# Three PSUM banks for 21 single-bank users, masks in quadrants, and a packed last down tile

### What does this kernel compute?

```python
c_q = _layernorm(x @ W_d_q.T + b_d_q, q_norm_g, q_norm_b)          # 256 -> 85
q_n, q_r = split(heads(c_q @ W_u_q.T + b_u_q)); q_r = _rotary(q_r)
c_kv = x @ W_d_kv.T + b_d_kv                                        # 256 -> 128 + 8
kv_n = _layernorm(c_kv[..., :128], kv_norm_g, kv_norm_b); k_r = _rotary(c_kv[..., 128:])
k_n, v = split(heads(kv_n @ W_u_kv.T + b_u_kv))
scores = where(causal, einsum('bhqd,bhkd->bhqk', q_full, k_full) / 4, -inf)
y = einsum('bhqk,bhkd->bhqd', softmax(scores), v)
x = _layernorm(x + y @ W_o.T + b_o)
hdn = silu((x @ gate_w.T) * gate_s) * ((x @ up_w.T) * up_s)         # 704 units
x = _layernorm(x + (hdn @ down_w.T) * down_s)
```

### What does the change do?

`y_bank` becomes a third single bank; the two halves of y are users of their own. With 21 users on three banks every user keeps the same bank in all slots. The mask of a score group is put in by four 64x64 matmuls instead of two of 128x128; the two that cross halves read a copy of the mask with its halves exchanged, loaded by two more transfers. The maxima of both query halves are transposed in one. In the last down tile, 64 units wide, the low part of the activations goes to partitions 64 to 127 of the high part's tile (VectorE does it, GpSimd did), and the weights are loaded twice, so one matmul of 128 rows takes the place of two of 64. The orders of all five engines are laid out anew; for TensorE the steady order is given in full.

```diff
+G_BANKS = 3
+SINGLES = [("down", 0), ("x1T", 3), ("mT1", 2), ("v", 1), ("gu0", 3), ("gu1", 3), ("gu2", 3), ("y0", 2), ("gu3", 3),
+           ("y1", 2), ("ytok0", 2), ("ytok1", 2), ("gu4", 3), ("latT", 0), ("ynT", 2), ("wo", 2), ("mT0", 1),
+           ("kr", 0), ("gu5", 3), ("kn", 0), ("q", 0)]
+PAIRS = [("t1", 2), ("t2", 2), ("t3", 2), ("t4", 2), ("t5", 2), ("s0", 1), ("s1", 1), ("s2", 1), ("s3", 1),
+         ("s4", 1), ("s5", 1), ("t0", 1)]
...
+        mask_across = sb("mask_across", [P, PER, P], BF16)
...
-        mx = sb("mx", [P, OCTS, TT, HALF])
-        neg_mT = sb("neg_mT", [HALF, OCTS, T], F32R)
+        mx = sb("mx", [P, OCTS, HALF, TT])
+        neg_mT = sb("neg_mT", [TT * HALF, OCTS, P], F32R)
...
-        y_bank = bank("y_bank")
         f_bank = bank("f_bank")
-        g_bank = [bank(f"g_bank{i}") for i in range(2)]
+        g_bank = [bank(f"g_bank{i}") for i in range(G_BANKS)]
...
-            return bank_at(g_bank, SINGLES, name, odd)
+            return g_bank[place(SINGLES, name) % G_BANKS]
...
+            for a in range(HALVES):
+                sp.dma_start(mask_across[BASE * a:BASE * (a + 1), :, :],
+                             maskb[BASE * (1 - a):BASE * (2 - a), 1:, :]).then_inc(ld_score, 16)
...
                 for a in range(HALVES):
                     view = o[:, a, :].rearrange("p (h k) -> p h k", k=w)[:, :, w - P:w]
-                    pe.matmul(view, identb_s[:, :], maskb_s[:, 0:pairs, :], start=True, stop=False, skip_group_check=True)
+                    for c in range(HALVES):
+                        rows, src = slice(BASE * c, BASE * (c + 1)), slice(BASE * (c ^ a), BASE * (c ^ a) + BASE)
+                        pe.matmul(view[rows], identb_s[src, src], (mask_across[src, 0:pairs, :] if a else maskb_s[src, 0:pairs, :]),
+                                  start=True, stop=False, skip_group_check=True)
...
-                for i in range(TT):
-                    mm = pe.transpose(g[0:HALF, i * P:(i + 1) * P], mx[:, o, i, :], identf_s[:, :])
-                mm.then_inc(mT_pe[o], 1)
+                pe.transpose(g[0:TT * HALF, 0:P], flat(mx[:, o, :, :]), identf_s[:, :]).then_inc(mT_pe[o], 1)
...
-                    after(pe, yraw_out[1 - q // 2], n if q else before)
-                o, vo = y_bank[:, :].rearrange("p (a t) -> p a t", a=2)[:, q % 2, :], v_ones[odd]
+                    bank_free(pe, t, count, SINGLES, f"y{q // 2}", G_BANKS)
+                o, vo = shared(f"y{q // 2}", odd)[:, :].rearrange("p (a t) -> p a t", a=2)[:, q % 2, :], v_ones[odd]
...
+                    else:
+                        mm = pe.matmul(o, h_h[:, j % 3, rows], wdn_h[:, j, :], start=False, stop=exact,
+                                       skip_group_check=True)
...
+            def last_hidden_lo(n):
+                j = FT - 1
+                dve.wait_ge(h_hi[j], n)
+                dve.tensor_tensor(h_h[LAST:P, j % 3, :], gu[0:LAST, j % 3, :], h_h[0:LAST, j % 3, :],
+                                  ALU.subtract).then_inc(h_lo[j], 1)
```

More of the change, by code:

```diff
@@ L232, in layer_program, with bank_free @@
         read_out.update({f"t{i}": p_exp[i] for i in range(GROUPS)})
-        def bank_free(pe, t, count, users, name):
-            i, back = place(users, name) - 2, 0
+        def bank_free(pe, t, count, users, name, banks=2):
+            i, back = place(users, name) - banks, 0
             while True:
@@ L245, in bank_free @@
                     return
-                i -= 2
+                i -= banks
         def three(pe, o, wh, wl, mh, ml, first, last, **kw):
@@ L378, in slot @@
                     store(t - 5, count(5))
+                if live(t, 1):
+                    rotated_key_rows(count(1), count(3), 1 - par)
+                    key_rows(count(1), count(3), 1 - par)
+                if live(t, 2):
+                    max_rows(count(2), par, 1)
+                if live(t, 1):
+                    query_rows(count(1), count(3), 1 - par, 0)
+                    query_rows(count(1), count(3), 1 - par, 1)
             run_slots(sp, slot, 0, 5, BATCH + 5)
@@ L397, in down @@
                     pe.wait_ge(wd_lo, 1)
-                bank_free(pe, t, count, SINGLES, "down")
+                bank_free(pe, t, count, SINGLES, "down", G_BANKS)
                 o = shared("down", odd)
@@ L410, in lat_transpose @@
                 pe.wait_ge(latn_out, n)
-                bank_free(pe, t, count, SINGLES, "latT")
+                bank_free(pe, t, count, SINGLES, "latT", G_BANKS)
                 transposes(shared("latT", odd), latn).then_inc(latT_pe, 1)
@@ L417, in queries @@
                 pe.wait_ge(latT_lo, n)
-                bank_free(pe, t, count, SINGLES, "q")
+                bank_free(pe, t, count, SINGLES, "q", G_BANKS)
                 o = shared("q", odd)
@@ L429, in rotated_keys @@
                 pe.wait_ge(latT_lo, n)
-                bank_free(pe, t, count, SINGLES, "kr")
+                bank_free(pe, t, count, SINGLES, "kr", G_BANKS)
                 o = shared("kr", odd)
@@ L438, in keys @@
                 pe.wait_ge(latT_lo, n)
-                bank_free(pe, t, count, SINGLES, "kn")
+                bank_free(pe, t, count, SINGLES, "kn", G_BANKS)
                 three(pe, shared("kn", odd)[:, 0:T], wkv_h[:, 0:P], wkv_l[:, 0:P], latT_h[:, 1, :], latT_l[:, 1, :],
@@ L446, in values @@
                 pe.wait_ge(latT_lo, n)
-                bank_free(pe, t, count, SINGLES, "v")
+                bank_free(pe, t, count, SINGLES, "v", G_BANKS)
                 o = shared("v", odd)
@@ L501, in scores_t, with pv @@
                 mm.then_inc(t_pe[i], 1)
-            def pv(n, before, odd, q):
+            def pv(t, count, n, odd, q):
                 if q == 0:
@@ L522, in to_tokens @@
                     pe.wait_ge(yraw_out[half], n)
-                bank_free(pe, t, count, SINGLES, f"ytok{i}")
+                bank_free(pe, t, count, SINGLES, f"ytok{i}", G_BANKS)
                 o = shared(f"ytok{i}", odd)
@@ L531, in y_transpose @@
                     pe.wait_ge(ytok_out[i], n)
-                bank_free(pe, t, count, SINGLES, "ynT")
+                bank_free(pe, t, count, SINGLES, "ynT", G_BANKS)
                 transposes(shared("ynT", odd), y_nat).then_inc(ynT_pe, 1)
@@ L538, in out_proj @@
                 pe.wait_ge(yT_lo, n)
-                bank_free(pe, t, count, SINGLES, "wo")
+                bank_free(pe, t, count, SINGLES, "wo", G_BANKS)
                 o = shared("wo", odd)
@@ L549, in x1_transpose @@
                 pe.wait_ge(x1_out, n)
-                bank_free(pe, t, count, SINGLES, "x1T")
+                bank_free(pe, t, count, SINGLES, "x1T", G_BANKS)
                 transposes(shared("x1T", odd), x1[odd]).then_inc(x1T_pe, 1)
@@ L555, in gate_up @@
                     pe.wait_ge(x1T_lo, n)
-                bank_free(pe, t, count, SINGLES, f"gu{j}")
+                bank_free(pe, t, count, SINGLES, f"gu{j}", G_BANKS)
                 o, cols = shared(f"gu{j}", odd), slice(j * P, (j + 1) * P)
@@ L567, in ff_down @@
                     after(pe, h_sum, before)
-                u = units(j)
                 for i in range(TT):
[L570 to L573, removed]
+                    rows, o = slice(i * P, (i + 1) * P), f_bank[:, i * D:(i + 1) * D]
+                    if j < FT - 1:
+                        mm = three(pe, o, h_h[:, j % 3, rows], h_l[:, j % 3, rows], wdn_h[:, j, :],
+                                   None if exact else wdn_l[:, j, :], j == 0 and i == 0, False, skip_group_check=True)
+                    else:
+                        mm = pe.matmul(o, h_h[:, j % 3, rows], wdn_h[:, j, :], start=False, stop=exact,
+                                       skip_group_check=True)
+                        if not exact:
+                            mm = pe.matmul(o, h_h[0:LAST, j % 3, rows], wdn_l[0:LAST, j, :], start=False, stop=True,
+                                           skip_group_check=True)
                 mm.then_inc(dn_pe[j], 1)
@@ L613, in slot @@
                     down(t, count, count(0), par)
-                if live(t, 4):
-                    ff_down(count(4), count(5), 4, exact)
+                if in_slot(t, 0):
+                    bias_products()
+                if live(t, 3):
+                    x1_transpose(t, count, count(3), 1 - par)
+                if live(t, 2):
+                    max_transpose(t, count, count(2), par, 1)
+                    scores_t(t, count, count(2), par, 1)
+                if in_slot(t, 0):
+                    v_bias_transpose()
@@ L616, in slot @@
+                if live(t, 2):
+                    scores_t(t, count, count(2), par, 2)
                 if live(t, 1):
-                    rotated_keys(t, count, count(1), 1 - par)
+                    values(t, count, count(1), 1 - par)
                 if live(t, 4):
                     ff_down(count(4), count(5), 5, exact)
-                if live(t, 1):
-                    values(t, count, count(1), 1 - par)
                 if live(t, 3):
```

(145 more changed lines are left out.)

122 lines of the change are left out of this document (25 added, 97 removed).

### What did one profiled run look like?

One profiled execution on the slowest core, in us unless ns is written; L12 is line 12 of the kernel. 1 busy time (PEld: TensorE's weight loads), 2 busy tenths in 40 slices (PEclk: granted clock), 3 DMA queues, 4 the chain that ended last, 5 costly groups with the idle time before them and its releaser, 6 DMA issues.

```text
span 529.7 us, 12825 instructions
## 1 busy us (share of the span) xinstructions
PE 472.9 (89%) x4353; PEld 381.1 (72%) x4384; DVE 357.2 (67%) x772; ACT 336.3 (63%) x632; POOL 298.8 (56%) x461
## 2 busy tenths in 40 slices
PE   2387869999999999999999999999999999989571
PEld 2265557787878787878788787878787877767461
DVE  3487444959686877868686958596868776754341
ACT  2534545677767777786868686767677776655342
POOL 4541423575656666566758475656566665555344
PEclk9999887999999999999999999999999999997977
DMA  8242332041414142322323141414041322200000
GB/s 261 104 119 69 93 85 81 22 133 51 126 37 125 37 119 63 95 86 71 109 64 116 40 139 40 139 40 126 34 125 33 99 61 78 86 21 21 21 13 28
DMA packets 40880, 42.51 MB, mean 80 GB/s; under 512 B 4240, under 2 KB 38160, under 8 KB 40848
## 3 DMA queue, kind: packets, MB, share of 16 engines
q1 hardware_dynamic: 40848, 42.08, 26.5%
HBM read 12.44 MB, written 4.19 MB: 31 GB/s over the span
## 4 chain that ended last, share of the span: by engine, by line
PE 82%; DVE 5%; ACT 4%; issue 3%; DMA 2%; POOL 1%; SPq 1%; ACTq 0%; POOLq 0%; DVEq 0%
PE g_bank L252 34%; PE f_bank L252 10%; PE pair_bank L474 8%; PE pair_bank L499 7%; PE y_bank L512 6%; PE pair_bank L465 5%; PE g_bank L390 4%; PE y_bank L516 3%; DMA probs<-in_wu 2%; PE g_bank L526 2%; PE g_bank L484 2%; DVE mx L1056 1%; ACT neg_mT L711 1%; ACT probs L793 0%; DVE gu L1097 0%
## 5 line engine op out<-in xcount | busy, mean ns | idle before, releaser
L1056 DVE TENSOR_REDUCE mx<-pair_bank 128x4 f32<-128x1024 f32 (+1 forms) x96 | 117.0, 1221 | 16.3 <-PE pair_bank L474 14.1
L1201 POOL TENSOR_TENSOR h_l<-gu,h_h 128x256 fp32r<-128x256 f32 x96 | 69.5, 731 | 101.7 <-ACT h_h L711 101.7
L793 ACT ACTIVATE probs<-pair_bank 128x1024 f32<-128x1024 f32 x96 | 98.5, 1026 | 21.2 <-PE pair_bank L499 21.1
L1193 POOL TENSOR_SCALAR_AFFINE_SELECT probs<-probs 128x512 f32<-128x512 f32 (+1 forms) x96 | 74.9, 789 | 29.0 <-ACT probs L793 28.7
L820 ACT ACTIVATE th<-g_bank,half_gs 128x256 f32<-128x256 f32 x96 | 45.5, 474 | 48.5 <-PE g_bank L252 48.5
L1093 DVE SCALAR_TENSOR_TENSOR gu<-th,g_bank 128x256 f32<-128x256 f32 x96 | 40.1, 418 | 39.0 <-ACT th L820 36.7
L252 PE MATMUL g_bank<-x1T_h,wg_h 128*128 128x256 f32 x192 | 57.5, 321 | 4.8 <-DVE gu L1097 2.2
L252 PE MATMUL f_bank<-wdn_h,h_h 128*128 128x256 f32 x192 | 57.5, 322 | 0.6 <-POOL h_l L1201 0.6
L474 PEld LDWEIGHTS pair_bank<-k_stack,q_stack 63*128 63x128 f32 x512 | 36.3, 188 | 27.7 <-issue 27.7
L474 PE MATMUL pair_bank<-k_stack,q_stack 63*128 63x256 f32 (+1 forms) x512 | 54.0, 310 | 0.0
L252 PE MATMUL g_bank<-x1T_l,wg_h 128*128 128x256 f32 x192 | 50.6, 285 | 0.0
(11 more groups left out here) (158 smaller groups left out, 1161.5 us busy)
## 6 DMA issues: line engine op xcount, KB each, us to landing
q_stack<-q_h SPq DMA_DIRECT2D x64, 128.0 KB, 2.1
k_stack<-kr_hl SPq DMA_DIRECT2D x48, 128.0 KB, 2.4
xT_raw<-in_xT SPq DMA_DIRECT2D x16, 256.0 KB, 2.6
k_stack<-kn_h SPq DMA_DIRECT2D x32, 128.0 KB, 2.4
q_stack<-q_l SPq DMA_DIRECT2D x32, 128.0 KB, 2.1
xb<-in_x SPq DMA_DIRECT2D x16, 256.0 KB, 2.8
out<-x SPq DMA_DIRECT2D x16, 256.0 KB, 2.2
k_stack<-kn_l SPq DMA_DIRECT2D x16, 128.0 KB, 2.5
```

The source lines that it names most:

```text
L793: nc.scalar.activation(flat(probs_of(i)), flat(pair(f"t{i}", odd)[:, :, :]), ACT.Exp, scale=DH ** -0.5).then_inc(p_exp[i], 1)
L1056: dve.tensor_reduce(row[:, :, j1:j1 + pairs], pair(f"s{i}", odd)[:, :, :].rearrange("p a (j k) -> p a j k", j=pairs), AX.X, ALU.max).then_ ...
L1193: masked = pool.affine_select(out=v, in_=v, compare_op=ALU.is_ge, fill=0.0, base=0, pattern=[[0, v.shape[1]], [1, P]], channel_multiplier=-1)
L1201: pool.tensor_tensor(h_l[0:u, j % 3, :], gu[0:u, j % 3, :], h_h[0:u, j % 3, :], ALU.subtract).then_inc(h_lo[j], 1)
```

### How fast was the old version?

| | |
|---|---|
| median of 3 runs | 533.32 us (530.71 to 533.71) |
| profiled execution | 531.85 us, span 529.7 us |
| mean granted TensorE clock | 0.968 of full speed |
| TensorE busy | 472.9 us, 89% |
| VectorE, ScalarE, GpSimd busy | 357.2, 336.3, 298.8 us (67%, 63%, 56%) |
| chain of waits that ended last | PE 82%, DVE 5%, ACT 4%, issue 3%, DMA 2% |
| DMA | 42.51 MB, mean 80 GB/s |

### Faster or slower?

The kernel now needs 7.1% less time.

| | before | after |
|---|---|---|
| median | 533.52 us (530.71 to 535.33, 4 runs) | 492.75 us (491.36 to 493.72, 4 runs) |
| ratio | | 0.929, 95% interval 0.9233 to 0.9348 |
| span of the profiled execution | 529.7 us | 492.0 us |
| TensorE busy | 472.9 us, 89% | 435.8 us, 89% |
| VectorE busy | 357.2 us, 67% | 356.5 us, 72% |

What follows compares the result with a forecast made beforehand. TensorE was taken to bound the kernel's middle: 0.43 + 0.22 + 0.3 + 0.3 + 0.5 = 1.75 us per slot, 25 us over some 14 slots, a third or more given back to waits; 515 us, between 503 and 530.

Steps and rivals of the forecast that it cites:

- 14 slots: Whole kernel: the sum of 1.75 us per slot was taken over some 14 full slots, giving 25 us.
- head and tail: Start and end of the kernel, said to be bound by latency: they stay within 2 us.
- each group pays one more change of shape, 0.09 us: TensorE's score groups with quadrant masks: one more tile-shape change each, a start after 0.21 us instead of 0.12.
- drops about six such changes, 0.5 us: TensorE's new order: score groups next to each other drop about six tile-shape changes, gaining 0.5 us per slot.
- The packed last down tile, 0.43 us: Last down tile: four 64-row matmuls taking 0.67 us become two of 128 rows, about 0.12 us each, giving 0.43 us.
- The masks, net 0.3 us: Score-group masks, some 1.8 us per slot: overlapping quadrants halve the streaming; after added shape changes, net 0.3 us gained.
- The transposes, 0.22 us: Two transposes of maxima: each goes from 0.22 to 0.11 us, 0.22 us together per slot.
- the engine stood until ScalarE had read the bank, 0.38 us: TensorE behind the first transpose of maxima: it waited 0.38 us; a third bank should take most, counted as 0.3 us.
- New waits should give a third or more back: TensorE's new order, 21 users on three banks: new waits should give back a third or more of the gain.

### Why was the prediction half of the measured gain?

The forecast was 515 us, from 503 to 530; measured were 492.75 us. It had the direction and what bounds the kernel right: TensorE sets the time between slots before and after, and the 2.41 us that each slot lost are TensorE's. Its sum was 1.75 us per slot over 14 slots, 25 us, of which new waits were to take back a third. Without that third it would have been about 508 us. So some 8 us of the miss are waits that never came, 0.66 us per slot (9 us) are terms that were sized too small, and the rest is head and tail. Point by point:

- **The main cause**: TensorE has less to do and changes its tile shape less often in every slot, and the new order on three banks lets it run without a wait. The time from slot to slot fell from 28.13 to 25.72 us. With the local changes alone (quadrant masks, one transpose of maxima, packed tile) in the old order it was 27.17 us and the kernel took 520.1 us against 528.2; the other 1.45 us come with order and banks together.
- **"each group pays one more change of shape, 0.09 us", the step that failed first.** A change of shape is where products of one tile shape follow products of another. Its price was read on one side of a change only, as the 0.21 us before it where 0.12 is usual. The product behind it is slow as well (0.22 us to the next start). With four changes of shape put in per slot and the same work, the slot took 0.77 us more: 0.19 us each, twice the forecast's. The Trainium skill, "TensorEngine Tiling (Array Packing)", Key Properties, says that "Mode switching requires drain"; by that rule each change should show a gap, and the traces agree, with 0.19 us. The terms that save changes, the tile's and the order's, were too small by this.
- **"drops about six such changes, 0.5 us".** Counted on the traces, the new order has five fewer than the old one with the same local changes (22 against 27 per slot), at 0.19 us some 0.96 us. That and the two waits of the old order with the local changes, about 0.19 us for the bank of the maxima and about 0.26 us around the last down tile, make up 1.41 us, against 1.45 measured. So the count of six was near, and its price was half of the true one. This split is a count on the rows; only the price of a change was tried by itself.
- **The packed last down tile, 0.43 us.** With it unpacked alone the slot took 0.61 us more (500.6 us in all). The chain's 0.67 us for the old tile ends at its last slow start; the slow starts ahead of it and behind it belong to it too.
- **The masks, net 0.3 us.** With whole masks alone the slot took 0.51 us more (499.0 us). That quadrants overlap was right: all four start within 10 ns. The same page of the Trainium skill, Theoretical Speedup, gives a speedup of up to 2 times where a dimension is 64 or less; the trace shows four 64x64 products of 256 columns done in 0.23 us with the change behind them, where two whole ones took 0.32 (325.58 to 325.90 in the rows below), 1.4 times. The forecast charged six more changes; it was three, since half of the groups stand behind products of another shape already. That made the term too small although each change costs more than the 0.09 us charged.
- **The transposes, 0.22 us.** Read from the rows, two fewer at 0.11 us each. It wasn't tried alone.
- **"the engine stood until ScalarE had read the bank, 0.38 us", of which 0.3 was counted.** The size was right, the reading was not: 0.38 us is the length of ScalarE's read-out, and TensorE was still running four other transposes in the first part of it. The kernel before has at this place, with two whole masks behind it:

```profile
324.30 0.60 PE L526 MATMUL g_bank<-identf_s,yraw 128*128 128x128 f32 x4
325.00 0.38 PE L252 MATMUL g_bank<-x1T_h,wg_h 128*128 128x256 f32 x1
325.22 0.28 PE L252 MATMUL g_bank<-x1T_l,wg_h 128*128 128x256 f32 x1
...
325.58 0.39 PE L465 MATMUL pair_bank<-mask_s 128*128 128x256 bf16 x2
325.90 0.50 PE L474 MATMUL pair_bank<-k_stack,q_stack 63*128 63x256 f32 x4
```

  The transposes take 0.70 us and the product behind them 0.22; in the changed kernel it is 0.42 for four and 0.20. That is 0.30 us lost per slot, which the new order on three banks gives back.
- **"New waits should give a third or more back" failed outright.** Over ten slots of the changed kernel TensorE's record shows no idle time (257.20 of 257.20 us), and the chain of waits is TensorE's alone. The forecast gave no row for this give-back; it took 21 users on three banks for a tight thing, though the trace of before had no wait on y's bank. What a missing bank would cost shows the other way round: the new order on two banks and a bank for y took 34.15 us per slot and 615 us.
- **14 slots.** The spans differ by 37.7 us, 15.6 times 2.41: head and tail, where slots are partly filled and which the forecast kept within 2 us, won 4 us more than 14 slots account for.

Set together, each local change taken back from the new order: 0.61 (tile) + 0.51 (masks) + 0.22 (transposes) are 1.34 us of the 2.41; the rest, 1.07, is order and bank. In a kernel with neither packed tile nor quadrants the new order would have 21 changes where the old one has 24, some 0.6 us, and there is the bank wait of 0.30 us; about 0.2 us stays unassigned. The local changes won only 0.96 us when they were put into the old order, since the parts depend on each other: there quadrants bring five more changes of shape instead of three (27 against 24, with two fewer for the tile), and a wait appears at the packed tile.

### What carries over to other kernels?

On an engine that is busy all the time, count changes of tile shape in its order like instructions, and price them on both sides, by start-to-start times of the last product ahead and the first behind. Laying products of one shape next to each other can be worth as much as cutting the work (here five changes fewer, 0.96 us by count, against 0.96 us for the local changes), but it bunches the users of PSUM: the same order took 25.72 us per slot with three banks in turn and 34.15 us with two. A step handed to another engine needs a place in that engine's list ahead of what itself waits for the bottleneck: VectorE's part of the packed tile, placed late, cost 1.8 us per slot (29.0 against 27.17).

### What did the hardware show that I had not expected?

- A change of tile shape between full products and 64-row ones costs TensorE 0.19 us at full clock, in two halves of about 0.10 us, one on each side of it. Slow starts also stand at changes to and from 32-column products and 64x64 quadrants; those weren't priced one by one.
- A change into quadrants seems cheaper than the others: 19 changes with whole masks against 22 with quadrants, with 0.85 us less streaming, differ by 0.51 us, so three more changes cost 0.34 us, 0.11 each.
- With waits the granted clock fell too, but not in every slot. With 2 us of waiting per slot (the old order with VectorE's part late) four slots had 3.4 us at half clock, 1.2 GHz, and took 30.5 to 30.6 us where the later ones, with the same wait at full clock, took 29.0; what made them different the runs don't show. In the new order on two banks, with some 5 us of waiting per slot, a slot without a fall took 32.7 us, one with 3.4 us at half clock 34.1, one with 6.8 us 35.7. The changed kernel, without waits, had no fall in its ten slots.
